# Residual stream of a local-attention transformer moved to features on partitions, with the TensorE program reordered

## The diff under test

The residual stream is kept with features on partitions (YF, one array per sequence; YC and XS likewise). The token shift becomes ScalarE copies of the lower 64 partitions and, one column later, of the upper 64 (`evac_y`, `skew`), and XS is turned by two transposes before its normalization. Y is turned once per sequence ahead of the layers. `project` and `ffn_out_mm` take the weights as the stationary operand and 256 columns in one product. At the end YF is turned back in four groups through KB (`turn_out`, then `finish` and a store per group). Every engine's `step` is reordered; those of TensorE and VectorE are shown.

```diff
-CHUNKS = [(0, 0), (0, 1), (0, 2), (0, 3), (1, 0), (0, 4), (0, 5), (1, 4), (1, 1), (1, 5), (1, 2), (1, 3)]
+CHUNKS = [(0, 0), (0, 1), (0, 2), (0, 3), (1, 0), (0, 4), (0, 5), (1, 4), (1, 5), (1, 1), (1, 2), (1, 3)]
...
-        Y = sb("Y", [P, NB * TILES, D])
+        YF = sb("YF", [P, NB, SEQ])
-        YC = sb("YC", [P, 2, TILES, D])
-        XS = sb("XS", [P, TILES, D])
+        YC = sb("YC", [P, 2, SEQ])
+        XS = sb("XS", [P, SEQ])
+        Y = V[:, 2, :, :].rearrange("p t n -> p (t n)").rearrange("p (k d) -> p k d", d=D)
...
+            def turn_y(b):
+                if not 0 <= b < NB:
+                    return
+                pe.wait_ge(y_ready, b + 1)
+                after(pe, yf_in, b - 1)
+                for t in range(TILES):
+                    last = tr((M0, M1)[b % 2][:, t * P:(t + 1) * P], Y[:, b * TILES + t, :], ident[:, :])
+                last.then_inc(xt_mm, 1)
...
-            pe.wait_ge(const_in, 16 * 5)
+                turn_y(b - 5)
+            pe.wait_ge(const_in, 16 * 3)
...
             def step(n):
+                sims(n - 2, 1, 2)
+                sims(n - 2, 1, 3)
+                qkv(n - 1, 8)
+                qkv(n - 1, 9)
+                attend(n - 3, 1, 0)
+                ffn_in_mm(n - 4, 0)
+                qkv(n - 1, 10)
+                qkv(n - 1, 11)
+                ffn_in_mm(n - 4, 1)
+                attend(n - 3, 1, 1)
+                ffn_in_mm(n - 4, 2)
                 project(n - 3, 0)
-                turn_y(n)
+                qkv(n, 0)
                 project(n - 3, 1)
-                qkv(n, 0)
+                qkv(n, 1)
                 turn(n - 1, 0)
-                qkv(n, 1)
                 turn(n - 1, 1)
+                qkv(n, 2)
                 turn(n - 1, 2)
-                qkv(n, 2)
                 turn(n - 1, 3)
+                qkv(n, 3)
                 sims(n - 1, 0, 0)
                 sims(n - 1, 0, 1)
+                sims(n - 1, 0, 2)
+                sims(n - 1, 0, 3)
                 turn(n - 1, 4)
-                sims(n - 1, 0, 2)
-                qkv(n, 3)
+                qkv(n, 4)
                 turn(n - 1, 5)
-                qkv(n, 4)
-                sims(n - 1, 0, 3)
+                turn(n - 1, 6)
+                turn_xs(n - 3)
+                ffn_out_mm(n - 4)
                 attend(n - 2, 0, 0)
-                shifted(n - 3)
+                sims(n - 1, 1, 0)
                 attend(n - 2, 0, 1)
-                ffn_out_mm(n - 4)
-                turn(n - 1, 6)
+                qkv(n, 5)
+                turn_xn(n - 3)
+                qkv(n, 6)
                 turn(n - 1, 7)
-                qkv(n, 5)
-                sims(n - 1, 1, 0)
+                qkv(n, 7)
                 sims(n - 1, 1, 1)
-                qkv(n, 6)
-                sims(n - 1, 1, 2)
-                sims(n - 1, 1, 3)
-                qkv(n, 7)
-                turn_xn(n - 3)
-                qkv(n, 8)
-                attend(n - 2, 1, 0)
-                ffn_in_mm(n - 3, 0)
-                qkv(n, 9)
-                attend(n - 2, 1, 1, 0)
-                ffn_in_mm(n - 3, 1)
-                attend(n - 2, 1, 1, 1)
-                qkv(n, 10)
-                qkv(n, 11)
-                ffn_in_mm(n - 3, 2)
-            def turn_y(n):
-                if not live(n):
-                    return
-                pe.wait_ge(y_ready, n + 1)
-                after(pe, u_done, 3 * (n - 3))
-                for t in range(TILES):
-                    last = tr(M1[:, t * P:(t + 1) * P], Y[:, (n % NB) * TILES + t, :], ident[:, :])
-                last.then_inc(xt_mm, 1)
+                if n == 0:
+                    turn_y(6)
+                    turn_y(7)
...
-            def project(m, t):
-                if not live(m):
-                    return
-                if t == 0:
-                    pe.wait_ge(ot_evac, 2 * m + 2)
-                    after(pe, u_done, 3 * m - 1)
+            def project(m, r):
+                if not live(m):
+                    return
+                pe.wait_ge(ot_evac, 2 * m + r + 1)
+                if r == 0:
+                    pe.wait_ge(yf_in, NB)
+                    if live(m - 1):
+                        pe.wait_ge(u_done, 3 * (m - 1) + 2)
                     pe.wait_ge(wo_in, 16 * (layer(m) + 1))
-                for blk in range(BLK):
-                    last = mm(M0t[:, t, :], OTS[:, blk, t * P:(t + 1) * P], Wo[:, layer(m) % 2, blk, :],
+                for blk in range(4 * r, 4 * r + 4):
+                    last = mm(M0[:, 0:SEQ], Wo[:, layer(m) % 2, blk, :], OTS[:, blk, :],
                               start=(blk == 0), stop=(blk == BLK - 1))
-                if t == TILES - 1:
+                if r == 1:
                     last.then_inc(pj_mm, 1)
-            def shifted(q):
+            def turn_xs(q):
                 if not live(q):
                     return
-                either(pe, (q + 3, yt_ready, q + 4), (q - 1, u_done, 3 * q))
-                pe.wait_ge(yc_ready, q + 1)
-                fx = M1[:, 0:TILES * HALF * 2].rearrange("p (t d) -> p t d", t=TILES)
-                mm(fx, shift[:, :], YC[:, q % 2, :, D // 2:D], start=True, stop=False, skip_group_check=True)
-                mm(fx[:, 1, :], carry[:, :], YC[:, q % 2, 0, D // 2:D], start=False, stop=True,
-                   skip_group_check=True).then_inc(fx_mm, 1)
+                pe.wait_ge(xs_ready, q + 1)
+                pe.wait_ge(yf_in, NB)
+                if live(q - 1):
+                    pe.wait_ge(u_done, 3 * (q - 1) + 3)
+                for t in range(TILES):
+                    last = tr(M1[:, t * P:(t + 1) * P], XS[:, t * P:(t + 1) * P], ident[:, :])
+                last.then_inc(xs_mm, 1)
...
                 pe.wait_ge(u_done, 3 * q + 3)
                 if live(q + 1):
-                    pe.wait_ge(yc_ready, q + 2)
-                for t in range(TILES):
-                    for k in range(len(FC)):
-                        rows = P if k < 2 else ONE + 1
-                        last = mm(M0t[:, t, :], U[0:rows, k, t * P:(t + 1) * P], W2[0:rows, layer(q) % 2, k, :],
-                                  start=(k == 0), stop=(k == len(FC) - 1))
+                    pe.wait_ge(yc_ready, q + 1 + 1)
+                for k in range(len(FC)):
+                    rows = P if k < 2 else ONE + 1
+                    last = mm(M0[:, 0:SEQ], W2[0:rows, layer(q) % 2, k, :], U[0:rows, k, :],
+                              start=(k == 0), stop=(k == len(FC) - 1))
                 last.then_inc(po_mm, 1)
...
             def evac_y(n):
                 if not live(n):
                     return
-                act.wait_ge(xt_mm, n + 1)
-                f(YT[0:D // 2, :], M1[0:D // 2, 0:SEQ], ACT.Copy)
-                f(YT[D // 2:D, 1:SEQ], M1[D // 2:D, 0:SEQ - 1], ACT.Copy).then_inc(yt_ready, 1)
+                if n < NB:
+                    act.wait_ge(yf_in, n + 1)
+                else:
+                    act.wait_ge(y_ready, n + 1)
+                after(act, chunk_mm, 12 * n)
+                f(YT[0:D // 2, :], YF[0:D // 2, n % NB, :], ACT.Copy)
+                f(YT[D // 2:D, 1:SEQ], YF[D // 2:D, n % NB, 0:SEQ - 1], ACT.Copy).then_inc(yt_ready, 1)
...
-            def low_half(q):
+            def skew(q):
                 if not live(q):
                     return
                 act.wait_ge(yc_ready, q + 1)
-                f(XS[:, :, 0:D // 2], YC[:, q % 2, :, 0:D // 2], ACT.Copy).then_inc(xs_lo, 1)
-            def high_half(q):
-                if not live(q):
-                    return
-                act.wait_ge(fx_mm, q + 1)
-                f(XS[:, :, D // 2:D], M1[:, 0:TILES * D // 2].rearrange("p (t d) -> p t d", t=TILES),
-                  ACT.Copy).then_inc(xs_hi, 1)
+                after(act, xs_mm, q)
+                f(XS[0:D // 2, :], YC[0:D // 2, q % 2, :], ACT.Copy)
+                f(XS[D // 2:D, 1:SEQ], YC[D // 2:D, q % 2, 0:SEQ - 1], ACT.Copy).then_inc(xs_ready, 1)
...
             def step(n):
+                squares_sum(n - 1, 3)
+                squares_sum(n - 1, 4)
+                maxima(n - 2, 1)
+                shifts(n - 2, 1)
+                rope(n - 1, 5)
+                sums(n - 2, 1)
+                squares_sum(n - 1, 5)
+                inverse_sums(n - 2, 1)
+                gated(n - 4, 0)
+                squares_sum(n - 1, 6)
+                squares_sum(n - 1, 7)
+                gated(n - 4, 1)
+                rope(n - 1, 6)
+                rope(n - 1, 7)
+                turned(n - 2, 0)
                 rope(n, 0)
+                turned(n - 2, 1)
+                rope(n, 1)
+                add_heads(n - 3)
                 squares_sum(n, 0)
-                add_heads(n - 3)
-                rope(n, 1)
+                gated(n - 4, 2)
                 rope(n, 2)
-                squares_sum(n, 1)
                 rope(n, 3)
                 maxima(n - 1, 0)
                 shifts(n - 1, 0)
+                stats(n - 3)
```

(233 more changed lines are left out.)

4 lines of the change are left out of this document (2 added, 2 removed).

## What the kernel has to compute

```python
def attn_layer(x, Wqkv, qs, ksc, Wo):
    q, k, v = jnp.split(x @ Wqkv, 3, -1)         # 16 heads of 64
    q = l2norm(q) * qs                           # k as well
    q = q * cos * scale + rotate_half(q) * sin * scale
    out = local_attention(q, k, v)               # windows of 32, each sees itself and the one before
    return out @ Wo
def ffn_layer(x, g, bln, W1, b1, W2, b2):
    xn = (x - mu) / jnp.sqrt(var + 1e-05) * g + bln
    a, gate = jnp.split(xn @ W1 + b1, 2, -1)
    return a * jax.nn.gelu(gate, approximate=False) @ W2 + b2
def shift_tokens(t):
    a, s = jnp.split(t, 2, -1)
    s = jnp.pad(s, ((0, 0), (1, 0), (0, 0)))[:, :-1]
    return jnp.concatenate([a, s], -1)
...
for i in range(DEPTH):
    x = attn_layer(shift_tokens(x), ...) + x
    x = ffn_layer(shift_tokens(x), ...) + x
```

## Baseline

| what | value |
|---|---|
| median of 3 runs | 1561.26 us (1559.97 to 1563.44) |
| profiled execution | 1562.88 us, span 1561.1 us |
| PE busy, share of the span | 1503.8 us, 96% |
| PE weight load (PEld) | 1027.7 us, 66% |
| DVE / ACT / POOL busy | 85% / 74% / 74% |
| 700 to 1000 us: PE, DVE, ACT, POOL busy | 300.00, 263.59, 232.88, 232.12 us; granted clock 1.00 |
| 0 to 100 us and 1500 to 1561 us: PE busy | 66.36 and 42.42 us |
| start of one `turn_y` to the next (760.98 to 791.56 us) | 30.58 us |

### One profiled run, no edit

How to read it: one execution, slowest core, us unless ns; L and a number is a source line. 1 busy time by engine, 2 the same in 40 slices (tenths; PEclk the granted TensorE clock), 3 DMA queues, 4 the chain that set the end, 5 groups by cost and what they waited for, 6 DMA issues and landing times.

```text
span 1561.1 us, 56985 instructions
## 1 busy us (share of the span) xinstructions
PE 1503.8 (96%) x24322; PEld 1027.7 (66%) x24322; DVE 1319.9 (85%) x2181; ACT 1147.4 (74%) x1938; POOL 1150.5 (74%) x1158
## 2 busy tenths in 40 slices
PE   5779999999999999999999999999999999999986
PEld 4346666666666676676667666666666666666664
DVE  7688888888888888888888888888888888888862
ACT  3467777777777777777777777777777777777762
POOL 4867877878787777778777877878787777878750
PEclk9899999999999999999999999999999999999998
DMA  7011111211131121113111211211131121112111
GB/s 213 1 28 42 39 29 27 53 28 41 46 74 41 28 51 43 41 41 79 28 28 43 64 42 40 67 28 28 47 73 41 41 52 28 28 27 53 28 33 47
DMA packets 50867, 70.67 MB, mean 45 GB/s; under 512 B 9396, under 2 KB 24504, under 8 KB 50616
## 3 DMA queue, kind: packets, MB, share of 16 engines
q1 hardware_dynamic: 48072, 64.41, 17.6%
q10 hardware_dynamic: 2544, 2.62, 0.5%
HBM read 18.77 MB, written 1.05 MB: 13 GB/s over the span
## 4 chain that ended last, share of the span: by engine, by line
PE 92%; DVE 2%; issue 2%; POOL 2%; ACT 2%; DMA 1%; SPq 0%; POOLq 0%; ACTq 0%; DVEq 0%
PE KB L442 33%; PE TQ L456 11%; PE M L522 10%; PE TQ L508 10%; PE SP L478 10%; PE M L557 9%; PE M L571 4%; PE M L533 1%; PE M L542 1%; PE M L421 1%; DMA gates<-in_g_ffn 1%; POOL PB L1046 1%; PE M L534 1%; POOL T L1060 0%; PE SP L344 0%
## 5 line engine op out<-in xcount | busy, mean ns | idle before, releaser
L442 PE MATMUL KB<-Wqkv,YT 128*128 128x512 f32 x1152 | 610.2, 619 | 15.0 <-ACT YT L653 10.7
L1060 POOL TENSOR_TENSOR T<-T 128x512 f32<-128x512 f32 x384 | 480.7, 1274 | 0.8 <-DVE T L887 0.7
L1071 POOL TENSOR_TENSOR T<-T,RN 128x512 f32<-128x512 f32 x384 | 388.6, 1044 | 93.3 <-ACT RN L663 93.3
L884 DVE TENSOR_TENSOR T<-KB,TA 128x512 f32<-128x512 f32 x384 | 261.9, 682 | 101.7 <-ACT SQ L745 97.3
L745 ACT ACTIVATE SQ<-KB 128x512 f32<-128x512 f32 x384 | 229.2, 597 | 103.3 <-PE KB L442 101.2
L898 DVE TENSOR_REDUCE SSQ<-SQ 128x8 f32<-128x512 f32 x384 | 254.9, 675 | 46.5 <-ACT SQ L745 46.5
L887 DVE TENSOR_TENSOR T<-KB,TB 128x512 f32<-128x512 f32 x384 | 260.7, 679 | 0.0
L456 PEld LDWEIGHTS TQ<-ident,T 128*128 128x128 f32 x1536 | 181.7, 142 | 110.7 <-issue 81.5
L442 PEld LDWEIGHTS KB<-Wqkv,YT 128*128 128x128 f32 x1152 | 181.7, 191 | 74.4 <-issue 25.2
L456 PE MATMUL TQ<-ident,T 128*128 128x128 f32 x1536 | 219.9, 276 | 3.9 <-ACT OTS L714 2.4
L478 PEld LDWEIGHTS SP<-KT,QT 64*32 64x32 f32 x12288 | 128.8, 105 | 129.2 <-issue 89.1
(11 more groups left out here) (75 smaller groups left out, 1750.8 us busy)
## 6 DMA issues: line engine op xcount, KB each, us to landing
PW<-PT SPq DMA_DIRECT2D x336, 128.0 KB
Wqkv<-in_L_ffn_Wqkv SPq DMA_DIRECT2D x15, 512.0 KB, 4.7
Wo<-in_L_ffn_Wo SPq DMA_DIRECT2D x6, 512.0 KB, 4.8
PW<-PT SPq DMA_DIRECT2D x48, 64.0 KB
W<-in_L_ffn_W SPq DMA_DIRECT2D x6, 341.0 KB
Wqkv<-in_L_ffn_Wqkv ACTq DMA_DIRECT2D x3, 512.0 KB, 9.3
T<-in_ctx ACTq DMA_DIRECT2D x4, 256.0 KB, 6.3
X<-in_x SPq DMA_DIRECT2D x4, 256.0 KB, 5.8
```

What stands on the lines that cost most here:

```text
L442: mm(KB[i % 2][:, :], YT[:, t * P:(t + 1) * P], Wqkv[:, layer(n) % 2, c * CH:(c + 1) * CH], start=True, stop=True).then_inc(chunk_mm, 1)
L884: tt(T1[:, (8 * n + i) % T1S, :].rearrange("p (k d) -> p k d", k=HPC), raw.rearrange("p (k d) -> p k d", k=HPC), wide(TA[:, layer(n):layer ...
L1060: tt(v, v, T2[:, (8 * n + i) % T2S, :], ALU.add).then_inc(added, 1)
L1071: tt(v, v, wide(r.rearrange("p (h a) -> p h a", a=1), 2, DH), ALU.mult).then_inc(qk_ready, 1)
```

## Timing with the edit

Change in run time: -3.6%.

The changed kernel takes 1504.64 us (median of 4 runs, 1501.18 to 1512.65) against 1561.49 us before; the ratio is 0.9643, 95% interval 0.9603 to 0.9682. The profiled execution took 1505.02 us, its span 1503.2 us.

A forecast was written before the change was run, and what follows sets the result against it. The prediction took TensorE to bound the steady state; its terms summed to 1.2 us less per sequence, 57 us over 48, or 1504 us, and some 7 us given back for new waits made 1511 us, range 1492 to 1545.

The forecast's parts named there:

- the sum: Forecast total of TensorE savings: 1.2 us less per sequence, 57 us over 48, or 1504 us.
- TensorE alone sets the time, the others keep up: Steady state: TensorE busy 300.00 of 300 us, so work removed there shortens the end directly if other engines keep up.
- The shift and carry products go, 0.59 us; two transposes go and two come: TensorE, per sequence: shift and carry products save 0.59 us, one border pair included; Y transposes save 0.22, XS transposes cost 0.22.
- Wider projection and second FFN products save 0.2 us: TensorE, per sequence: 256 columns per product in the projection and second FFN product save about 0.2 us.
- Three pairs of group borders go, nine groups to six, one pair with the shift, so 0.40 us more: TensorE, per sequence: partial-array groups fall from nine to six; at 0.20 us a pair, the other two pairs save 0.40 us.
- Some 7 us come back as waits for the two KB banks: QKV chunks 1 to 3 stand closer together with only two KB banks; new waits give back some 7 us.
- The slow case that the forecast named: Scores in one block leave rope too little time; TensorE waits 1.6 us per sequence, about 1580 us; slower overall: chance 0.09.

## Afterwards

### Why the prediction came out near, and where two of its steps missed

The forecast was 1511 us by a sum of 1504; measured were 1504.64, against 1561.49 before. The main cause is the one it named: TensorE had no idle time in the middle of the program, and the change took work and group borders off it. (A partial-array group is a run of scores or attention products, which use part of the array; its borders are the two changes from and to full-array work.) A unit, one sequence in one layer, fell from 30.53 to 28.92 us where TensorE does not stop, 1.61 us less, where the sum had 1.2. Of that, 0.51 us a unit came back, for another reason than the forecast gave, where it had allowed 0.15 (7 us over 48 units). Over the 44 units between the second and the last but two the net is 44 x 1.10 = 48.6 us; the second unit starts its projection 6.1 us earlier (142.5 for 148.6 us) and the end after those units is 3.1 us shorter. Together that is the 57.9 us by which the span fell.

- *TensorE alone sets the time, the others keep up.* Held for the other engines. VectorE rose from 263.6 to 273.4 us of the 300 between 700 and 1000 us, and no wait for it shows among TensorE's from 200 to 1450 us. TensorE's own instructions did not keep up, as the last step below tells.
- *The shift and carry products go, 0.59 us; two transposes go and two come.* Held, as read off the rows.
- *Wider projection and second FFN products save 0.2 us.* Held, 0.18: 3.58 to 3.45 and 1.44 to 1.39 us.
- *Three pairs of group borders go, nine groups to six, one pair with the shift, so 0.40 us more.* Mis-sized. The trace of the changed kernel has five groups, since the second tile's scores run on across the end of a step, so three pairs go beside the one with the shift. And the rest of the unit gave 0.85 us between usual units, not 0.40: QKV 0.50, turning 0.19, attention 0.16, first FFN product 0.04, scores 0.04 more. Three pairs at 0.20 would be 0.60 of it. The 0.16 of the attention come on top, from its last group, which ran in two parts before: with three groups put back into the changed kernel, this one among them, attention took 0.16 us more again, and the unit some 0.72 more (an estimate, with a hidden wait of 0.27 taken off). In the old layout, three pairs taken away alone gave 0.60 us in the shortest unit. Breaking the group of 128 score products of the changed kernel in two cost 0.19 us at its borders, as forecast, but only 0.08 in all, since the scores then ran 0.10 faster. So a pair cost some 0.20 us in the work beside it, and what regrouping did to the products of the group came on top; the remaining 0.1 us of the 0.85 no run explains. The Trainium skill, in "TensorEngine Tiling (Array Packing)", Key Properties, says that changing the tiling mode drains TensorE; the QKV product between two groups agrees, 1.06 us for 0.86 between two full-array operations.
- *Some 7 us come back as waits for the two KB banks.* This step failed: no such wait is left in the steady part, and 21 us came back by the supply of TensorE's own instructions. They arrive in packets of 256. Where what is left of the 256 ahead, mostly small partial-array products, runs out before the next packet is there, TensorE stops, for up to 1.6 us: at every such stop of 0.1 us or more at most 2.29 us of work was left when the packet started, everywhere else at least 2.49. Putting 128 unused instructions ahead of the program moved the long units by three and kept the stops at the borders of blocks of 256; splitting the 128 score products into 64 and 64 left 8.7 of 21.2 us and gave 1498.83 us. The slow case that the forecast named, scores in one block that leave VectorE too little time and cost 1.6 us in each sequence, did not come about either: stops do fall into that block, but not by VectorE and not in each sequence.

So the sum came out near because a saving taken too small (1.2 for 1.61 us a unit) and a loss taken too small (0.15 for 0.51), for the wrong reason, cancelled. That was luck, and how much of it, the kernel before with only its groups merged to six shows: its shortest unit fell to 29.93 us and its time rose to 1598.04, since its unit of 1025 instructions brings a block border to nearly the same dense place each time. The changed unit has 975, so the border wanders and only some units are hit. That the smaller count itself paid is argued and not shown: no run changed the number of instructions of a unit and nothing else.

What stays open: why some packets start late, and that is most of the loss: 18.0 of the 21 us in the changed kernel lie behind packets that started 1.6 us or more after the block ahead had begun to run. One started 9.3 us after it, with only one packet of another instruction queue about until the last microsecond before it. And the share of layout against grouping is known to some 0.3 us a unit only, because regrouping moves other waits.

### What to carry to other kernels

Where one engine never idles, add up start-to-start times on it and count its mode changes in the trace's order, across the end of a loop body too. Before packing many small instructions together, find where every 256th instruction falls and read from the trace when the packet behind it starts: in this case's traces TensorE stopped wherever less than some 2.2 us of work was left at that time. Time saved inside a dense stretch is lost again if the next block isn't there. Where the border falls depends on the number of instructions per loop, 1025 or 975 here. An idle row put down to "issue" in the middle of a run of like instructions is the sign to look for.

### What the runs showed of the hardware that was not expected

TensorE's instructions came in packets of 16 KB, 256 instructions, and a packet took 0.88 to 1.9 us. In the kernel before, 116 of 168 started 0.2 to 1.4 us after the first instruction of the block ahead, the latest 3.1 us after it; in the changed kernel 88 of 167, the latest 9.5 us after it. The first instruction of a packet ran 1.2 us after its landing at the earliest (1.17 to 1.34 over the runs with stops). The largest stops were 1.6 us in the steady part of the changed kernel and 1.97 with the groups of the old layout merged to six. The Trainium skill, in "Runtime: NRT & Kernel Launch", Instruction fetch mechanics, gives the same block of 256 instructions and calls the cost of crossing its border mostly hidden. In the steady part of the kernel before it was hidden wholly (0.0 us idle); in the changed one it cost 21 us, and here the measurement decides.
